# A DLRM tower: pairs numbered by distance in three tiles, and a fourth feature looked up on TensorE

### What does this kernel compute?

```python
e = stack([tbl_f[ids[:, f]] for f in range(27)], axis=1)   # 512 x 27 x 128, fp32
dots = einsum('bfd,bgd->bfg', e, e)[:, TRIU_I, TRIU_J]     # 351 pairs f < g
h = concatenate([e.reshape(512, -1), dots, dense_ctx], 1)  # 3456 + 351 + 16
h = maximum(h @ W_top1 + b_top1, 0)                        # 3823 x 512
h = maximum(h @ W_top2 + b_top2, 0)                        # 512 x 256
y = h @ W_top3                                             # 256 x 1
```

### Which lines change?

Feature 21 joins the features that are looked up, so `GM`, the group of features 21 to 23, gathers two features and not three, and is filled from two sources. Pairs are numbered by first feature and cyclic distance (1 to 13), 351 rows in three tiles, with the dense features and the bias in the free rows. The scratch is one array of 729 rows by 128 samples: each of four stores writes a quadrant's 27 x 27 pieces of 32 samples, each load reads rows of 128 samples. The wait for all one-hot chunks ahead of weight splits is replaced by one for the chunks in that place. One more feature is held (10, not 9), and one more weight buffer is there.

```diff
-W_SLOTS = 5
+W_SLOTS = 6
+GM = G - 2
+LOOKED = (GX * GF, GX * GF + 1, GX * GF + 2, GM * GF)
+NL = len(LOOKED)
-CHUNKS = GF * VC
+CHUNKS = NL * VC
-SEQ = SEQ[:-1] + ((0, GX), SEQ[-1]) + tuple((1, g) for g in (4, 5, GX, 6, 7))
-SEQ += tuple((t, g) for t in (2, 3) for g in (0, 1, 2, 3, GX, 4, 5, 6, 7))
+SEQ = SEQ[:-2] + ((0, GX), SEQ[-1], (0, GM)) + tuple((1, g) for g in (4, 5, GX, 6, GM))
+SEQ += tuple((t, g) for t in (2, 3) for g in (0, 1, 2, GX, 3, 4, GM, 5, 6))
-HELD = 9
+HELD = 10
-BLOCKS = ((0, 11), (11, 18), (18, 23), (23, 27))
-NZ = len(BLOCKS)
-AUX = 1 + NDENSE
-ROW0 = (0, 0, 0, AUX)
+FAR = F // 2
+FS = ((0, 9), (9, 18), (18, F - 1))
+NZ = len(FS)
+AUX = 11
+ROW0 = (0, 0, AUX)
+HALVES = ((0,), (1, 2))
+LOADS_OF = (1, 3)
-W0 = NA - 2 * GF
+TABLE_HOMES = 6
+W0 = NA - TABLE_HOMES
...
-def built(n):
-    return min(VC + VC // 2 + 2 * (n + 1), CHUNKS)
-def looked(n):
-    return VC if n < 0 else min(VC + VC // 2 + 2 * n, CHUNKS)
+def looked(n):
+    return VC if n < 0 else (VC + VC // 2 + 2 * n if n < 7 else min(3 * n + 6, CHUNKS))
+def place(q):
+    return (q - CHUNKS) % HOT_SLOTS
+def free_after(k):
+    return max(q + 1 for q in range(CHUNKS) if k == W0 or HOT0 + place(q) // 2 == k)
+def built(n):
+    return looked(n + 1) if n >= 0 else VC + VC // 2
...
-        def store_dots(queue, r):
-            a, e = BLOCKS[r]
-            queue.dma_start(scratch[r], dots[:, a:e, :].rearrange("p g i -> p (g i)")).then_inc(dots_stored[r], 16)
+        def store_dots(queue, j):
+            dst = bass.AP(tensor=scratch.tensor, offset=j * QUAD, ap=[[P * F, F], [P, F], [1, QUAD]])
+            queue.dma_start(dst, dots[QUAD * j:QUAD * j + F, :, :]).then_inc(dots_stored, 16)
         def load_block(queue, r):
-            a, e = BLOCKS[r]
-            pairs, w = e * (e - a), (e - a) * QUAD
-            src = bass.AP(tensor=scratch[r].tensor, offset=0, ap=[[QUAD, pairs], [QUAD * w, 4], [1, QUAD]])
-            queue.dma_start(z[ROW0[r]:ROW0[r] + pairs, r, :].rearrange("p (j i) -> p j i", j=4),
-                            src).then_inc(z_loaded[r // 2], 16)
+            f, e = FS[r]
+            src = bass.AP(tensor=scratch.tensor, offset=(f * (F + 1) + 1) * P, ap=[[P * (F + 1), e - f], [P, FAR], [1, P]])
+            queue.dma_start(z[ROW0[r]:TOP[r], r, :], src).then_inc(z_loaded[r > 0], 16)
+        def load_far(queue):
+            src = bass.AP(tensor=scratch.tensor, offset=(FAR + 1) * P, ap=[[P * (F + 1), FAR], [1, P]])
+            queue.dma_start(z[TOP[-1]:TOP[-1] + FAR, NZ - 1, :], src).then_inc(z_loaded[1], 16)
...
-                mine = range(NZ) if t < T - 1 else (0, 2)
-                for r in mine:
-                    store_dots(nc.sync, r)
-                for r in mine:
-                    sp.wait_ge(dots_stored[r], 16 * (t + 1))
+                for j in range(4) if t < T - 1 else (0, 1):
+                    store_dots(nc.sync, j)
+                sp.wait_ge(dots_stored, 64 * (t + 1))
+                for r in range(NZ) if t < T - 1 else (0, 1):
                     load_block(nc.sync, r)
+                if t < T - 1:
+                    load_far(nc.sync)
...
-                if SPLITS[i] == ("w", HOT0):
-                    act.wait_ge(ones_used, CHUNKS)
+                kind, k = SPLITS[i]
+                if kind == "w" and HOT0 <= k <= W0:
+                    act.wait_ge(ones_used, free_after(k))
+                if SPLITS[i] in (("t", TABLE_HOMES), ("t", TABLE_HOMES + 1)):
+                    act.wait_ge(ones_used, VC)
...
-                    for r in (2 * h, 2 * h + 1):
+                    for r in HALVES[h]:
```

More of the change, by code:

```diff
@@ L37 @@
 GATHERS = tuple(n for n in range(N) if SEQ[n][1] != GX)
-HELD = 9
+HELD = 10
 FIRST_HALF = 1
 BETWEEN = 2
-BLOCKS = ((0, 11), (11, 18), (18, 23), (23, 27))
-NZ = len(BLOCKS)
-AUX = 1 + NDENSE
-ROW0 = (0, 0, 0, AUX)
+FAR = F // 2
[3 more added lines that the diff above has]
+ROW0 = (0, 0, AUX)
+TOP = tuple(a + (e - f) * FAR for a, (f, e) in zip(ROW0, FS))
+DENSE = ((NZ - 1, 1, 0, AUX - 1), (0, TOP[0], AUX - 1, NDENSE))
+HALVES = ((0,), (1, 2))
+LOADS_OF = (1, 3)
 NW = F + NZ
@@ L57 @@
 TURNS = ((0, AT_START),)
-for n_ in range((NA - 3) // 2):
-    more = ((("t", 3 + n_ // 2),) if n_ in (0, 2, 4) else ()) + (("w", 3 + 2 * n_), ("w", 4 + 2 * n_))
+w_ = 3
+for n_ in range(NA // 2):
+    more = ((("t", 3 + n_ // 2),) if n_ in (0, 2, 4) else (("t", n_ + 1),) if n_ in (5, 6) else ()) + tuple(("w", k) for k in range(w_, min(w_ + (2 if n_ < 8 else 3), NA)))
+    w_ += len([x for x in more if x[0] == "w"])
     SPLITS += more
     TURNS += ((TURNS[-1][1], TURNS[-1][1] + len(more)),)
-assert sorted(SPLITS) == [("t", i) for i in range(2 * GF)] + [("w", i) for i in range(NA)]
+assert sorted(SPLITS) == [("t", i) for i in range(2 * NL)] + [("w", i) for i in range(NA)]
 DONE = {x: i + 1 for i, x in enumerate(SPLITS)}
-assert all(e * (e - a) + r <= P for (a, e), r in zip(BLOCKS, ROW0))
+assert TOP[0] + NDENSE - AUX + 1 <= P and TOP[1] <= P and TOP[2] + FAR <= P
 def features_summed(n):
     return min(GF * max(n, 1), GF * N - HELD)
+def looked(n):
[4 more added lines that the diff above has]
+    return max(q + 1 for q in range(CHUNKS) if k == W0 or HOT0 + place(q) // 2 == k)
 def built(n):
-    return min(VC + VC // 2 + 2 * (n + 1), CHUNKS)
-def looked(n):
-    return VC if n < 0 else min(VC + VC // 2 + 2 * n, CHUNKS)
+    return looked(n + 1) if n >= 0 else VC + VC // 2
 def build(nc, ids, ids_t, tables, w1_emb, w1_rest, w2, b2, w3, dense_t, scratch, out):
@@ L119, in build @@
         y_t = w_raw[0:T, 1, 0:P]
[L122 to L125, removed]
+        looked_up = sb("looked_up", [P, NL, B])
+        ids_int = looked_up[0:NL, 0, :].bitcast(i32)
+        one_row = w_hi[0:NL, HOT0 - 1, 0:NL * P]
+        ids_float = w_lo[0:NL, HOT0 - 1, :]
         table_row = sb("table_row", [P, VC])
@@ L131, in build @@
         h2_ps = bank("h2_ps")
-        look_ps = (dot_ps[0], dot_ps[1], dot_ps[0])
-        id_ps = (h2_ps, h1_ps[1], h2_ps)
+        look_ps = (dot_ps[0], dot_ps[1], dot_ps[0], dot_ps[1])
+        id_ps = (h2_ps, h1_ps[1], h2_ps, h2_ps)
         ids_loaded = sem("ids_loaded")
@@ L158, in build @@
         dots_copied = sem("dots_copied")
-        dots_stored = [sem(f"dots_stored{r}") for r in range(NZ)]
+        dots_stored = sem("dots_stored")
         dense_loaded = sem("dense_loaded")
@@ L183, in split_home @@
             kind, k = SPLITS[i]
-            return of[:, W0 + k, :] if kind == "t" else of[:, k, :]
+            return of[:, W0 + k % TABLE_HOMES, :] if kind == "t" else of[:, k, :]
         def raw_slot(i):
@@ L194, in ones, with of_group @@
         def ones(q):
-            b = q % HOT_SLOTS
-            return (w_hi, w_lo)[b // 6][:, HOT0 + b % 6, :]
+            b = place(q)
+            return (w_hi, w_lo)[b % 2][:, HOT0 + b // 2, :]
+        def of_group(g):
+            return [c for c in range(GF) if g * GF + c not in LOOKED]
         def values(n):
@@ L201, in values @@
             if g == GX:
-                return looked_up[:, :, t * P:(t + 1) * P]
-            return tr_ps[GATHERS.index(n) % TR_BANKS][:, 0:GF * P].rearrange("p (f b) -> p f b", f=GF)
+                return ((looked_up[:, 0:GF, t * P:(t + 1) * P], slice(0, GF)),)
+            in_bank = tr_ps[GATHERS.index(n) % TR_BANKS][:, 0:GF * P].rearrange("p (f b) -> p f b", f=GF)
+            if g == GM:
+                return (looked_up[:, GF:NL, t * P:(t + 1) * P], slice(0, 1)), (in_bank[:, 1:GF, :], slice(1, GF))
+            return ((in_bank, slice(0, GF)),)
         def h1t_ps(t, h):
@@ L235, in load_w @@
                     half = VC // 2 * D
-                    src = tables[GX * GF + k // 2].rearrange("(p c) d -> p (c d)", p=P)[:, k % 2 * half:(k % 2 + 1) * half]
+                    src = tables[LOOKED[k // 2]].rearrange("(p c) d -> p (c d)", p=P)[:, k % 2 * half:(k % 2 + 1) * half]
                 elif k < F:
@@ L253, in _ @@
                     sp.wait_ge(z_ready, 2 * t)
-                sp.dma_start(z[1:AUX, NZ - 1, :], dense_t[:, t * P:(t + 1) * P]).then_inc(dense_loaded, 16)
+                for r, row, a, e in DENSE:
+                    sp.dma_start(z[row:row + e - a, r, :], dense_t[a:e, t * P:(t + 1) * P]).then_inc(dense_loaded, 16)
                 sp.wait_ge(dots_copied, 2 * (t + 1))
@@ L257, in _ @@
                     for h in range(2):
-                        sp.wait_ge(z_loaded[h], 32 * t)
-                mine = range(NZ) if t < T - 1 else (0, 2)
-                for r in mine:
-                    store_dots(nc.sync, r)
-                for r in mine:
-                    sp.wait_ge(dots_stored[r], 16 * (t + 1))
+                        sp.wait_ge(z_loaded[h], 16 * LOADS_OF[h] * t)
+                for j in range(4) if t < T - 1 else (0, 1):
+                    store_dots(nc.sync, j)
+                sp.wait_ge(dots_stored, 64 * (t + 1))
+                for r in range(NZ) if t < T - 1 else (0, 1):
                     load_block(nc.sync, r)
+                if t < T - 1:
```

(91 more changed lines are left out.)

### Where does the old version spend its time?

The page is one execution under the profiler, slowest core; times in us unless marked ns, Lnnn a source line. Parts: engine busy times, 40 slices in busy tenths (PEclk is TensorE's granted clock), DMA queues, the critical chain, the costliest instruction groups (busy, mean ns, idle before and its releaser), DMA issues.

```text
span 153.8 us, 3845 instructions
## 1 busy us (share of the span) xinstructions
PE 139.5 (91%) x1619; PEld 108.8 (71%) x1619; DVE 77.9 (51%) x148; ACT 61.7 (40%) x132; POOL 96.0 (62%) x103
## 2 busy tenths in 40 slices
PE   5999979988866999899999999999999999899672
PEld 3765657766544877788877988888778888778451
DVE  4999999996444583467014363042223351242312
ACT  3357476655655865253213242342223322600030
POOL 3777778877777777777777777777777770000000
PEclk9999999999999999999999999999999999999999
DMA  4994478888676588364222552222223720006100
GB/s 101 276 383 142 119 206 248 255 224 261 192 184 198 190 246 226 104 179 99 51 57 51 147 129 68 51 51 51 58 60 103 169 66 28 4 4 163 21 0 1
DMA packets 19911, 19.86 MB, mean 129 GB/s; under 512 B 10735, under 2 KB 13619, under 8 KB 19894
## 3 DMA queue, kind: packets, MB, share of 16 engines
q1 hardware_dynamic: 15566, 13.01, 28.6%
q0 software_dynamic: 3072, 6.30, 16.2%
q10 hardware_dynamic: 1256, 0.31, 0.9%
HBM read 17.83 MB, written 1.77 MB: 127 GB/s over the span
## 4 chain that ended last, share of the span: by engine, by line
PE 50%; POOL 28%; issue 9%; DMA 8%; ACT 2%; DVE 1%; ACTq 0%; DVEq 0%
PE h_ps L515 35%; POOL rows L284 28%; PE dot_ps L546 6%; PE tr_ps L488 4%; DMA rows<-tbl_dram,idx 4%; PE h_ps L579 3%; DMA z<-scratch_dram 2%; DMA scratch_dram<-dots 1%; DMA idx<-ids_dram 1%; PE h_ps L568 1%; ACT emb_sm L302 1%; DVE dots L403 0%; ACT emb_hi L307 0%; DVE h L436 0%; DVE z_lo L416 0%
## 5 line engine op out<-in xcount | busy, mean ns | idle before, releaser
L284 POOL DMA_INDIRECT rows<-tbl_dram,idx x96 | 95.2, 991 | 30.5 <-issue 28.4
L515 PE MATMUL h_ps<-w_hi,emb_hi 128*128 128x512 f32 x108 | 44.7, 414 | 0.2 <-DVE w_lo L384 0.2
L515 PE MATMUL h_ps<-w_hi,emb_lo 128*128 128x512 f32 x108 | 42.6, 394 | 0.0
L515 PE MATMUL h_ps<-w_lo,emb_hi 128*128 128x512 f32 x108 | 42.3, 392 | 0.0
L379 DVE TENSOR_TENSOR emb_lo<-tr_ps,emb_hi 128x384 fp32r<-128x384 f32 x32 | 17.8, 557 | 43.9 <-ACT emb_hi L307 43.7
L302 ACT ACTIVATE emb_sm<-tr_ps 128x384 f32<-128x384 f32 x32 | 18.0, 561 | 55.1 <-PE tr_ps L488 55.1
L515 PEld LDWEIGHTS h_ps<-w_hi,emb_lo 128*128 128x128 f32 x108 | 20.3, 188 | 4.6
L515 PEld LDWEIGHTS h_ps<-w_hi,emb_hi 128*128 128x128 f32 x108 | 20.3, 188 | 4.0 <-issue 0.6
L515 PEld LDWEIGHTS h_ps<-w_lo,emb_hi 128*128 128x128 f32 x108 | 20.4, 189 | 3.5
L384 DVE TENSOR_TENSOR w_lo<-w_raw,w_hi 128x512 fp32r<-128x512 f32 x33 | 21.6, 692 | 0.0
L488 PE MATMUL tr_ps<-ident,rows 128*128 128x128 f32 x96 | 16.1, 278 | 4.7 <-DMA rows<-tbl_dram,idx 4.6
(11 more groups left out here) (57 smaller groups left out, 112.9 us busy)
## 6 DMA issues: line engine op xcount, KB each, us to landing
w_raw<-w_emb_dram SPq DMA_DIRECT2D x24, 256.0 KB, 3.0
rows<-tbl_dram,idx POOLq DMA_INDIRECT x96
w_raw<-w_rest_dram SPq DMA_DIRECT2D x4, 256.0 KB, 2.8
emb_sm<-tbl_dram SPq DMA_DIRECT2D x3, 256.0 KB, 3.8
emb_sm<-w_emb_dram SPq DMA_DIRECT2D x3, 256.0 KB, 6.1
w_raw<-tbl_dram SPq DMA_DIRECT2D x3, 256.0 KB
scratch_dram<-dots SPq DMA_DIRECT2D x4, 176.0 KB, 2.4
w_raw<-w_dram SPq DMA_DIRECT2D x2, 256.0 KB
```

The lines of the kernel that those rows point to most:

```text
L284: nc.gpsimd.indirect_dma_start(out=rows[:, i % ROW_SLOTS, c, :], out_offset=None, in_=tables[f][:, :], in_offset=bass.IndirectOffsetOnAxis ...
L515: return nc.tensor.matmul(h1_ps[t % 2][:], lo if m == 2 else hi, (w_lo if m == 1 else w_hi)[:, w, :], start=start and m == 0, stop=stop an ...
```

### How long did it take before?

| what | value |
|---|---|
| median of 3 runs | 155.62 us (154.95 to 157.19) |
| the profiled execution's time | 155.62 us |
| its span in the profile | 153.8 us |
| TensorE matmul busy | 139.5 us, 91% |
| VectorE busy | 77.9 us, 51% |
| ScalarE busy | 61.7 us, 40% |
| GpSimd busy | 96.0 us, 62% |
| DMA | 19,911 packets, 19.86 MB, 10,735 of them under 512 B |
| chain of waits, by engine | PE 50%, POOL 28%, issue 9%, DMA 8% |

### Faster or slower?

Slower: a run takes 3.9% more time than it did.

The changed kernel took 164.58 us (median of 12 executions, 160.7 to 168.9) against 156.59 us for the kernel before (154.21 to 159.19). The ratio is 1.039, with a 95% interval of 1.026 to 1.051. The two fastest, 160.70 and 162.54 us, had 0.999 and 0.989.

A forecast was written before the change was run, and what follows sets the result against it. From about 50 us to the last transposes TensorE was taken to set the time, with waits for rows before; +0.5 (lookup) - 3.1 (tiles) - 0.7 (held feature) + 0.8 (round trip) = -2.5, rounded to 153.0 us, range 149.8 to 156.2.

The forecast's parts named there:

- The round trip through DRAM: Stores of dots and loads of z: 2.23 us store and 3.21 us load become 4 and 2.2, +0.8 us.
- counted once, at the end: The forecast's sum held one store-and-load term for the trip from dots to z, +0.8 us.
- full clock throughout: TensorE, busy for all of 100 to 110 us at full granted clock; 0.25 us per 512-column matmul.
- Three tiles instead of four: Pair matmuls on TensorE: 3 fewer in each of 4 batch tiles, 12 in all, -3.1 us.
- The fourth lookup: Before 60 us: 4.1 us of lookup matmuls on TensorE, mostly held by its idle time; 0 to +1 us.
- the tenth held feature: At the end: one more held feature lets the last dot products start about 0.7 us earlier.
- The strongest way to the other side: VectorE, already full: its 6 us of one-hot building reach TensorE whole, giving 158.6 us; no chance of its own.

### Why was the prediction wrong?

It forecast 153.0 us, a little faster, and the kernel became slower. The main cause is the new form of the stores of `dots`, 128-byte pieces from 27 partitions. With nothing but their destination made contiguous, so that the loads brought mixed pairs in the same amount, the kernel took 154.83 us and not 164.58. With the pairs and their stores alone, without the fourth lookup, it took 166.41 us against 156.69 before.

- **The round trip through DRAM was priced at +0.8 us: this step failed.** The prediction gave the store 4 us and the load 2.2. The load came near: in the last tile it is 2.45 us on the chain. The store took 5.79 us from its first issue to the first load, and 2.07 us before. Two costs had no term in the estimate. SyncE needs about 0.80 us to issue one such store, against 0.43 before. And a store from 27 partitions moves slowly: with 32 partitions, and 18% more pieces, it took 4.55 us and the kernel 159.19 us. A third change is not parted from these: every load now waits for all four stores and not for its own. With contiguous stores, where that wait stays, the store took 3.29 us.
- **The round trip was counted once, at the end: this failed too.** It runs in all four tiles. From the end of the last copy of the dots to the end of the last split of `z` it grew by 4.1, 3.1, 2.8 and 3.2 us, in the first tile from 8.16 to 12.25 us. With contiguous stores it took 9.4, 8.7, 9.1 and 7.6 us, and TensorE waited for `z` only in the last tile. So the schedule had room for about 9 us in the first three tiles and not for 11 to 12. TensorE waited for `z` 5.9 us in all, 2.8 us of it in the first three tiles, against 1.3 us before and 0.9 us with contiguous stores. A full TensorE in the profile before had hidden how little room there was.
- **TensorE was priced at full clock throughout: this failed as a consequence.** Before 132.08 us TensorE had run three pair matmuls in 2.7 us, before 152.84 us none in 3.1 us. Behind these two stretches the granted clock had a mean of 0.57 over 4 us and of 0.66 over 5 us, so that it stood at 1.2 GHz and not 2.4 for most of them. That is about 3.4 us of the 163.2. The Trainium skill's page TensorE: Matmul & The Clock Gate, section HAM oscillation — how this bites in real kernels, describes waits for DMA after which the clock restarts low; the trace agrees, with 2.71 us for six matmuls that take 1.67 us at full clock. The clock is not the main loss: the fastest execution, with a mean clock of 0.999, still took 160.70 us.
- **Three tiles instead of four were priced at -3.1 us: roughly right.** With contiguous stores and four weight buffers, three tiles took 157.31 us; four tiles with the old stores and loads took 159.68 us. The difference is -2.4 us (-2.0 by the ratios to the kernel before), and it also contains what the slower stores still cost (3.3 us against 2.1 at the end).
- **The fourth lookup was priced at 0 to +1 us and the tenth held feature at -0.7 us: these fit, by subtraction, but are not measured apart.** The kernel with both, the old pairs and stores, and four weight buffers took 3.0 us more than the kernel before. Two buffers less cost 2.5 us in the kernel with contiguous stores, measured from six to four; the kernel before had five. That leaves some 0.5 us or a little more for the two together, and the intervals of the three runs leave about 1.7 us to either side. The idle time of 40 to 50 us did take the new work: TensorE was busy for 9.79 us of it and for 6.89 us before.
- **The strongest way to the other side was named wrongly.** The prediction saw 158.6 us coming from VectorE, whose 6 us of building would reach TensorE whole. VectorE did get busier, 8.85 us of 40 to 50 us against 5.47, but the run with contiguous stores keeps all of that work and is at 154.83 us.

How the two faults of the stores share the loss stays partly open, because waiting and clock do not add up in a line. Mending the partitions alone gave back 5.4 us by the medians (164.58 - 159.19), mending the pieces alone 9.75 us, both 10.1 us (164.58 - 154.49). By the ratios it is 3.8, 7.8 and 8.6 us.

That the partitions work through the number of DMA engines was not shown directly. The Trainium skill's page DMA: Bandwidth & Descriptors, section Why a DMA increments its semaphore by 16 and not by 1, has a DMA use the largest number of engines up to 16 that divides the slowest dimensions of both sides. An estimate by that page is 9 for 27 partitions and 16 for 32. The traces agree in part. With contiguous rows the peak DMA share was 0.53 from 27 partitions, near 9 of 16, and 0.93 from 32. With 128-byte pieces the peak was 132 GB/s against 206, but the share with 27 partitions reached 0.89, more than 9 of 16.

### What carries over to other kernels?

A layout that moves small pieces from the loads to the stores has to be priced on both sides, with the issue of each DMA and the number of partitions that it spans, not by the count of pieces alone. A round trip that is hidden has a deadline: read from the trace how many us lie between the end of its last step and the matmul that needs it, in every tile and not just in the last, before it is made longer. A wait that opens on a busy TensorE can cost more than its own length, since the clock may come back low.

### What did the runs show of the hardware?

- The time to issue a store on SyncE (median) was longer with small pieces, but did not follow their number: 0.32 us for 27 rows of 3,456 bytes and 0.42 us for 32 such rows, 0.80 us for 729 pieces of 128 bytes from 27 partitions, and 0.67 us for 864 such pieces from 32.
- Five more partitions made the stores of 128-byte pieces faster although they moved more: 5.79 us with 27 and 4.55 us with 32 partitions in the last tile. With contiguous rows it was 3.29 against 2.91 us there, and no gain in the first three tiles (3.6 to 4.0 against 4.0 to 5.0 us).
- The clock fell after waits that were not long, but not after each of them. In the changed kernel waits of 0.77 and 0.96 us with three matmuls between them were followed by 4 us at a mean of 0.57. With the pairs and their stores alone, waits of 0.90 and 0.97 us with three matmuls between them were followed by 4 us at 1.00.
